# Two casts of a three-way bf16 split, moved from VectorE to ScalarE

## The diff under test

Two functions move from the program of VectorE to that of ScalarE, with the same waits and the same counts on `rope`. On ScalarE the high cast stands after the copy of the shift rows and before the exponential of tile 5, and the middle cast between those of tiles 6 and 7. The subtractions stay on VectorE.

```diff
 # ScalarE
+            def high_part(f):
+                act.wait_ge(rope, f.n * 7 + 3)
+                if f.least >= 2:
+                    act.wait_ge(stack_out[f.par], f.half * 16 * PART_WRITES)
+                act.copy(parts[f.par][:, 0, :], rot[:, :]).then_inc(rope, 1)
+
+            def middle_part(f):
+                act.wait_ge(rope, f.n * 7 + 5)
+                act.copy(parts[f.par][:, 1, :], rest[:, :]).then_inc(rope, 1)
...
                 if p is not None:
                     copy_shift_rows(p)
+                if f is not None:
+                    high_part(f)
...
                 if b is not None:
-                    exps(b, 5, 6, 7)
+                    exps(b, 5, 6)
+                if f is not None:
+                    middle_part(f)
+                if b is not None:
+                    exps(b, 7)
 # VectorE
-            def high_part(f):
-                dve.wait_ge(rope, f.n * 7 + 3)
-                if f.least >= 2:
-                    dve.wait_ge(stack_out[f.par], f.half * 16 * PART_WRITES)
-                dve.tensor_copy(parts[f.par][:, 0, :], rot[:, :]).then_inc(rope, 1)
-
...
-            def middle_part(f):
-                dve.wait_ge(rope, f.n * 7 + 5)
-                dve.tensor_copy(parts[f.par][:, 1, :], rest[:, :]).then_inc(rope, 1)
...
                 front(rotated)
-                front(high_part)
                 front(rest_of_high)
                 if p is not None:
                     bias_v(p)
-                front(middle_part)
                 maximum(m, 0, 1)
                 front(low_part)
```

## What the kernel has to compute

```python
Q = _apply_rope(Q, cos, sin)          # real = cos*ue - sin*uo, the odd half is zero
K = _apply_rope(K, cos, sin)
scores = jnp.einsum('bhqd,bhkd->bhqk', Q, K) * (1.0 / jnp.sqrt(hs))
scores = jnp.where(causal, scores, -10000000000.0)
att = jax.nn.softmax(scores, axis=-1)
y = jnp.einsum('bhqk,bhkd->bhqd', att, V)
...
x = _layernorm(x + y @ Wo.T + bo)
x = _layernorm(x + ffn(x))            # top 2 of 8 experts, gelu, capacity with a fallback
```

## Baseline

| | |
|---|---|
| median of 3 runs (lowest, highest) | 794.13 us (792.42 to 797.68) |
| the profiled execution | 792.69 us, its span 790.8 us |
| busy, of the span | PE 628.5 (79%), DVE 536.4 (68%), ACT 368.2 (47%), POOL 356.9 (45%) |
| busy in 300 to 400 us | PE 89.59, DVE 80.86, ACT 58.09, POOL 47.51 |
| high cast, L1177, in the step of 400 us | DVE 401.49 to 401.94 |
| middle cast, L1185, same step | DVE 402.65 to 403.33 |
| low part, L1189, same step | DVE 404.45 to 404.86 |
| copy of the shift rows, L1038, same step | ACT 401.58 to 401.84 |
| the same piece one step later (L1185 at 402.65 and 417.73) | a step is about 15.05 us |

### Profiler output for the unedited kernel

The page is one execution under the profiler, slowest core; times in us unless marked ns, Lnnn a source line. Parts: engine busy times, 40 slices in busy tenths (PEclk is TensorE's granted clock), DMA queues, the critical chain, the costliest instruction groups (busy, mean ns, idle before and its releaser), DMA issues.

```text
span 790.8 us, 21207 instructions
## 1 busy us (share of the span) xinstructions
PE 628.5 (79%) x6860; PEld 414.9 (52%) x6860; DVE 536.4 (68%) x1477; ACT 368.2 (47%) x741; POOL 356.9 (45%) x589
## 2 busy tenths in 40 slices
PE   1278798888988988889898998886979879969900
PEld 0034455655555555555565555553656556757700
DVE  7265887887788788788878878742978964332141
ACT  0004555555555565655655555564455115543300
POOL 7103445444444544544444444452144277744524
PEclk9988999999999999999999999999999979989965
DMA  2334342232233232223223222200022015335420
GB/s 61 86 102 143 106 113 69 69 84 71 69 79 73 66 80 70 68 73 80 64 72 80 70 69 73 50 17 15 27 81 66 23 42 168 92 105 142 115 79 28
DMA packets 99092, 60.14 MB, mean 76 GB/s; under 512 B 20774, under 2 KB 89242, under 8 KB 99024
## 3 DMA queue, kind: packets, MB, share of 16 engines
q1 hardware_dynamic: 97000, 55.78, 27.3%
q0 software_dynamic: 2048, 3.80, 1.5%
HBM read 32.05 MB, written 27.71 MB: 76 GB/s over the span
## 4 chain that ended last, share of the span: by engine, by line
PE 29%; DVE 24%; POOL 14%; issue 14%; SPq 8%; DMA 5%; ACT 4%; DVEq 1%; POOLq 1%; ACTq 0%
DVE row_max L1237 8%; PE bank L775 6%; POOL probs L1596 6%; PE bank L727 5%; SPq L552 4%; PE bank L985 3%; PE bank L971 3%; PE bank L779 2%; ACT probs L1019 2%; POOL rstd L1591 2%; PE bank L805 2%; PE bank L737 2%; DMA KM<-stacked_parts 2%; PE bank L828 2%; SPq L538 1%
## 5 line engine op out<-in xcount | busy, mean ns | idle before, releaser
L1596 POOL TENSOR_SCALAR_AFFINE_SELECT probs<-probs 128x256 f32<-128x256 f32 (+1 forms) x384 | 185.7, 488 | 275.5 <-ACT probs L1019 269.6
L1019 ACT ACTIVATE probs<-bank 128x512 f32<-128x512 f32 x384 | 219.5, 600 | 126.4 <-PE bank L760 124.5
L1237 DVE TENSOR_REDUCE row_max<-bank 128x2 f32<-128x512 f32 (+8 forms) x384 | 192.1, 548 | 74.8 <-PE bank L737 74.8
L760 PE MATMUL bank<-q_ring,KM 128*128 128x256 bf16 (+1 forms) x1024 | 132.7, 248 | 0.6 <-DMA q_ring<-shift_out 0.4
L727 PE MATMUL bank<-KM,q_ring 128*32 128x512 bf16 (+6 forms) x1536 | 102.2, 340 | 21.7 <-DMA KM<-stacked_parts 13.1
L775 PE MATMUL bank<-probs,V 128*32 128x256 f32 x1024 | 82.2, 393 | 14.2 <-POOL probs L1596 14.2
L760 PEld LDWEIGHTS bank<-q_ring,KM 128*128 128x128 bf16 x1024 | 81.3, 98 | 11.2 <-issue 1.7
L828 PE MATMUL bank<-x1T_all,fw 128*128 (+1 forms) x128 | 66.8, 671 | 2.8 <-ACT KM L1032 2.5
L901 PEld LDWEIGHTS bank<-fw,KM 128*128 128x128 f32 x512 | 59.8, 193 | 7.5 <-issue 4.3
L901 PE MATMUL bank<-fw,KM 128*128 128x128 f32 x512 | 61.5, 278 | 2.4 <-ACT KM L1032 1.4
L727 PEld LDWEIGHTS bank<-KM,q_ring 128*32 128x32 bf16 x1536 | 35.3, 96 | 52.3 <-DVE row_max L1237 28.1
(11 more groups left out here) (178 smaller groups left out, 985.3 us busy)
## 6 DMA issues: line engine op xcount, KB each, us to landing
stacked_parts<-parts SPq DMA_DIRECT2D x128, 64.0 KB, 2.1
KM<-stacked_parts SPq DMA_DIRECT2D x128, 48.0 KB
q_ring<-stacked_parts SPq DMA_DIRECT2D x96, 48.0 KB
x_in<-in_L_attn_x SPq DMA_DIRECT2D x32, 128.0 KB, 2.2
stacked_parts<-parts SPq DMA_DIRECT2D x32, 128.0 KB, 2.0
x_rows<-x SPq DMA_DIRECT2D x32, 128.0 KB, 2.0
x_in<-x_rows SPq DMA_DIRECT2D x16, 256.0 KB, 3.0
out<-y_out SPq DMA_DIRECT2D x16, 256.0 KB, 2.4
```

The costliest lines, as they stand in the source:

```text
L760: mm = pe.matmul(score_ps[i % 2][:, h * width:(h + 1) * width], KM[b.mod][:, first + h, j, kb * P:(kb + 1) * P], QS[b.mod][:, j, kb * P:T] ...
L1019: act.activation(probs[:, i, :], score_ps[i % 2][:, :], ACT.Exp, scale=SCALE).then_inc(p_sb, 1)
L1237: reduced = dve.tensor_reduce(row_max[:, s, g0:g0 + count], max_ring[u % 2][:, at:at + count * keys].rearrange("p (g k) -> p g k", k=keys) ...
L1596: pool.affine_select(out=diag, in_=diag, pattern=[[0, heads], [1, P]], compare_op=ALU.is_ge, fill=0.0, base=0, channel_multiplier=-1).then ...
```

## Measured

Run time stayed within half a per cent, up by 0.37%.

The changed kernel took 797.53 us (median of 20 runs), against 794.14 us for the kernel before (20 runs): 1.0037 times, 95% interval 1.0021 to 1.0054. It is slower by 3.4 us, where 3 us less were forecast; 797.53 us itself lies inside the range of 783 to 802 us. The profiled execution has a span of 795.8 us (before: 790.8 us). The profiled run of the kernel before took 792.69 us, 1.45 us less than its median, so the profiles differ by 5.0 us where the medians differ by 3.4 us.

A forecast was written before the change was run, and what follows sets the result against it. No engine saturated: a loop through VectorE, TensorE, ScalarE and GpSimd sets the attention pipeline's pace. 27 steps x about -0.1 us = -2.7 us, so 791 us from 794.13, 80% range 783 to 802.

The forecast's parts named there:

- the one way to slower that the prediction named: Attention steps: residual, held by middle cast, passes the transposes' start by 0.3 to 0.4 us; some 804 us; over 1% slower: 0.19.
- The high cast on ScalarE lets the subtraction start 0.3 us later: Attention step, ScalarE: high cast follows the shift-row copy, ending near 402.2 against 401.94, so the subtraction starts 0.3 us later.
- The reduction of the maxima starts 0.15 to 0.2 us earlier, and TensorE can take at most 0.18 us of it: VectorE, attention step: without the 0.68 us middle cast ahead, reduction starts 0.15 to 0.2 us earlier; TensorE gains at most 0.18.
- The residual comes 0.5 us later: Attention step: residual ends near 405.65, not 405.19; the transposes' 0.65 us slack shrinks to about nothing, eating part of the gain.
- 27 steps of 0.1 us make 2.7 us: Attention pipeline: 27 full steps of about 15.05 us each change by about -0.1 us, in sum -2.7 us.
- The stack transfers (the reads of the parts from DRAM) move by 0.3 us into their own idle time: Attention step, transfers of the stacked parts: they move by 0.3 us into their idle time.

## Review

### Why the prediction was wrong

The main cause of the loss is the new place of the middle cast. On ScalarE it stands behind an exponential that can start only when TensorE has passed the row maxima, and these wait for the parts of the sequence before, which come through DRAM. The steady steps had time for that; the first ten steps, in which parts come late, had not, and lost 4.6 us. With the same cast one place earlier on ScalarE, ahead of that exponential, 3.5 us of them came back and the kernel was level with the one before (0.9993, 0.9977 to 1.0008). With the casts left as changed and only the part writes sent earlier by SyncE, the kernel took 790.85 us, and the kernel before with the same order 791.81 us: the loss goes through the transfers of the parts.

How the 4.6 us are made up is read from single traces and was not taken apart by a run. Three things lie in them. One sequence's late parts make the next one's late: a stretch from first maxima to first maxima took 16.18 us, and 15.31 us in the kernel before. Two writes of the low part landed 3.3 and 2.9 us after their last issue, where 1.5 us is usual, each with a fetch of instructions beside it, and at the waits that follow them (1.44 and 1.05 us) the changed kernel fell back by 1.5 and 1.3 us. And TensorE's clock was at its lower level for longer (the granted clock was 0.50 from 66.7 to 73.5 us, 0.75 before, and 0.57 from 178.9 to 182.9 us, behind one of these waits). The kernel with the middle cast one place earlier had one such late landing and not two.

The time itself, 797.53 us, lay inside the predicted range of 783 to 802 us by the range's width: the one way to slower that the prediction named is not the one that was measured.

Point by point:

- *The high cast on ScalarE lets the subtraction start 0.3 us later.* Right in kind, 0.2 us by the traces: 0.93 us behind the matmul that puts the shift rows in place (L748, once in each step), not 0.72 us.
- *The reduction of the maxima starts 0.15 to 0.2 us earlier, and TensorE can take at most 0.18 us of it.* Right in kind, a little smaller: it starts 1.90 us behind L748, not 2.00 us. TensorE's wait of 0.18 us is gone, and its eight matmuls behind the reduction end 0.09 us earlier.
- *The residual comes 0.5 us later, so that the transposes of the normalised rows lose nearly all of their slack, which eats a part of the gain.* Right as to the slack, but nothing was eaten: the transposes follow L748 by 4.50 us, against 4.59 us before, and by the same 4.50 us with the middle cast one place earlier. With the cast one place later the slack was overrun and the kernel took 811.8 us, so the named way to slower is real but needs one exponential more.
- *27 steps of 0.1 us make 2.7 us.* The size per step was right, 0.08 us measured in each of 19 steady steps. The number of steps was not: this is the step of the prediction that failed. It took one step in the middle of the run for all, and the first ten go by another limit. By the starts of L748 the changed kernel went from 1.1 us ahead in the second step to 4.6 us behind in the tenth; the steady steps gave back 1.6 us, and attention ended 3.1 us late.
- *The stack transfers (the reads of the parts from DRAM) move by 0.3 us into their own idle time.* Right for the steady step: the reads start 7.82 us behind L748, not 7.61 us, and TensorE wants them 0.09 us sooner, and still no wait shows there. For the opening this is the term that the prediction wrongly put at nothing. There was no idle time to move into: SyncE loads constants between the writes and the reads, and TensorE's waits for stacked parts grew from 4.5 to 8.0 us between 60 and 200 us.

The high cast has no measured part in the loss of the opening: moved alone it left the tenth step 0.7 us behind the kernel before, and the middle cast moved alone 4.3 us. Alone the high cast cost 6.3 us in another way (801.8 us, against 795.5 us for the kernel before on the same chip), since the middle cast, still on VectorE, then ran into the reduction and every step grew by 0.28 us. The move of the middle cast alone cost as much as the whole change (1.0032).

The Trainium skill, page "Perfetto Trace Analysis", section "Optimizing Scalar/DVE Operations", says that work which ScalarE or VectorE can do may be worth moving to ScalarE where VectorE is saturated. VectorE was busy for 68% of the span here, and the traces show what the move was worth: not the 19.6 us of work taken off, but 0.08 us a step, by the one wait that ended on VectorE.

What stays open, besides the shares of the three things above: with the middle cast one place earlier, the tenth step still began 1.1 us behind the kernel before, and with the part writes sent first it began 1.2 us later in the changed kernel than in the kernel before with that order. In the first of these profiles one part write landed late (3.3 us after its last issue) just ahead of the loss; in the second TensorE waited 1.30 us for parts at 114 us, and 0.43 us in the kernel that it is compared with. Each rests on one profile, and the cause was not isolated.

### What to carry to other kernels

When an operation moves to another in-order engine, its new place takes over the waits of everything ahead of it there: ask what the instruction in front waits for, and whether that leads back to the operation's own result of one step before. Put it into the idle time ahead of such a wait, not behind it. And read slack in the opening of a pipeline as well as in a middle step: here the reads of the parts had some 0.5 us to spare in a steady step of the changed kernel (an estimate: the last read issued at 417.71 us, 2.6 us to landing as in the chains, its matmuls at 420.80 us), and none while the queue also loaded constants.

### What the runs showed of the hardware

Late landings of a transfer came together with fetches of instructions. The part writes of the low part land 1.5 us after the end of their last issue in the steady steps. In the changed kernel that took 3.3 and 2.9 us at two places, and at each of them a packet of the instruction queue q8 lies among those of the write. The transfers of the kernel after between 136 and 137 us (queue: packets, MB, share of 16 engines; and the write: count, size, us to landing):

```profile
q8 instruction: 1, 0.02, 9.5%
...
stacked_parts<-parts SPq DMA_DIRECT2D x1, 64.0 KB, 3.9
```

The share of 9.5% of 16 engines over 1 us is 1.5 us of one engine. The second place has such a packet in 168 to 169 us (8.6%). In the kernel before the packets of q8 fell ahead of the writes of the low part or behind their landing (one starts in 164 to 165 us, ahead of the first packets of such a write), and no write between 120 and 190 us landed late. With SyncE's order as before, it happened twice in each of the three kernels with the middle cast behind the exponential of tile 6 or 7, and once in each of the two others with a cast on ScalarE. So every late landing between 120 and 190 us comes with such a packet within 2 us of the write's last issue. The reverse doesn't hold: in the kernel before such a packet started 1.6 us after the last issue, when that write had just landed. It is a coincidence in time and was not tried by itself; a packet of the other instruction queue, q14, in 135 to 136 us of the kernel before lay among those of such a write too, and that one landed in 1.6 us. With the part writes sent first, the kernel before had one such landing too (3.1 us, a packet in 163 to 164 us), and its step stayed at 15.07 us: the time that the new order gave was enough to take it up.

The Trainium skill, page "Runtime: NRT & Kernel Launch", section "Instruction fetch mechanics", says that each sequencer fetches its program in blocks of 16 KiB through a DMA queue of its own, and that this is mostly hidden. The trace agrees on the size on one queue, 24 packets of 0.39 MB together on q8, or 16 KB each; the other instruction queue, q14, carried 21 packets of 0.17 MB, or 8 KB each. How much of the fetches is hidden no run here shows.

The granted clock of TensorE was low in both kernels in the opening, for 6.8 us from 66.7 us in the changed kernel (mean 0.50) and with a mean of 0.75 in the same stretch of the kernel before. In the changed kernel it fell once more from 178.9 to 182.9 us, behind one of the waits for late parts (columns: stretch, length, busy us of PE, PEld, DVE, ACT and POOL, PEclk, DMA share, GB/s):

```profile
176.60:178.90 2.30, 1.32 (x21) 0.74 (x21) 0.97 (x3) 1.08 (x3) 1.04 (x2) 1.00 0.42 129
178.90:182.90 4.00, 3.92 (x32) 1.97 (x36) 1.86 (x4) 1.39 (x3) 0.41 (x1) 0.57 0.27 59
```

A mean of 0.57 is nearly all of it at the lower of the two levels, 1.2 GHz. TensorE had idled for 1.05 us before it; the four matmuls of the output projection then took 1.20 us, not 0.69 us. So this wait cost more than its length. It was not the main cause: with only the middle cast moved the clock stayed at 1.00 from 100 to 240 us, and the tenth step began 4.29 us late all the same.

VectorE's cast of 128x256 from float32 to bf16 is no fixed price: its median was 0.33 us for the high part and 0.68 us for the middle part, at the same shapes, in the kernel before. The middle cast (402.65 to 403.33 us) ran beside a mask operation of GpSimd:

```profile
402.55 0.64 POOL L1596 TENSOR_SCALAR_AFFINE_SELECT probs<-probs 128x512 f32<-128x512 f32 x1 [0.76 <-ACT probs L1019]
```

Whether that is the reason was not tried. ScalarE took 0.40 us for each of the two casts.
